# Last block's gamma and beta taken from another buffer, and the u term of the last four tiles moved from ScalarE and VectorE to TensorE

### What is the reference?

```python
shared_out = relu(h @ up_w) ** 2 @ down_w            # the "down" product
routed_out = ((h @ fc1_w) @ expert_w * rw) @ fc2_w    # added to it in the same product
ff  = shared_out + routed_out
y   = layernorm(ff) * ln_gamma + ln_beta
out = x2 + layernorm(y)                               # no gamma and beta here
```

```
out = x2 + c5 * u + c7 + c6 * gamma + c4 * beta       # c4..c7: one number for each row
```

### What was edited?

For block 15, `post` reads gamma and beta from `gbf[1]`, and `copies` no longer loads `gbp` for it. In the last form, ScalarE no longer makes c5 * u + c7. It makes two diagonal matrices for each tile, the identity times the high (bf16) part of c5 and the identity times the low part. TensorE adds diagonal times u to the banks that hold c6 * gamma + c4 * beta, so a chunk is 12 matmuls of 512 columns and not 4. VectorE makes one pass over a chunk: PSUM + c7 + x2. Two small VectorE operations, for the high and the low part of c5, are new ahead of the others.

```diff
@@ the tiles
-    wtail = [bF(o, 2048) for o in E_W]
+    udiag = bB(E_W[0], 1024).rearrange("p (t h c) -> p t h c", t=4, h=2)
+    c5h = bB(E_CROW + 2112, 4)
+    c5l = bF(E_CROW + 2128, 4)
@@ TensorE, the chunks
             for j in range(4):
                 cs = slice(pc * 2048 + j * 512, pc * 2048 + (j + 1) * 512)
-                it = te.matmul(pbf[4 * (c % 2) + j], crow[:, t * 128 : (t + 1) * 128], gb4[:, cs],
-                               start=True, stop=True)
+                te.matmul(pbf[4 * (c % 2) + j], crow[:, t * 128 : (t + 1) * 128], gb4[:, cs],
+                          start=True, stop=False)
+            for h in range(2):
+                if pc == 0:
+                    te.wait_ge(sem["tw"], 2 * t + h + 1)
+                if c == 0 and h == 0:
+                    te.wait_ge(sem["ut"], 32)
+                for j in range(4):
+                    it = te.matmul(pbf[4 * (c % 2) + j], udiag[:, t, h], utail[:, 4 * pc + j, t],
+                                   start=False, stop=(h == 1))
             it.then_inc(sem["tq"], 1)
@@ ScalarE, copies(f)
+            if f == 15:
+                return
             se.wait_ge(sem["gbc"], 32)
             se.wait_ge(sem["pd"], f)
             for w in range(2):
@@ ScalarE, after coef_rstd(1)
-        se.wait_ge(sem["ut"], 32)
-        for c in range(8):
-            t, pc = c // 2, c % 2
-            if c >= 2:
-                se.wait_ge(sem["tb"], c - 1)
-            se.activation(wtail[c % 2].rearrange("p (f c) -> p f c", f=4), utail[:, 4 * pc : 4 * pc + 4, t], AF.Identity,
-                          bias=cf[7][:, t : t + 1], scale=cf[5][:, t : t + 1]).then_inc(sem["tw"], 1)
+        for t in range(4):
+            se.activation(udiag[:, t, 0], id_bf, AF.Identity, scale=cf[5][:, t : t + 1]).then_inc(sem["tw"], 1)
+            if t == 0:
+                se.wait_ge(sem["tb"], 2)
+            se.activation(udiag[:, t, 1], id_bf, AF.Identity, scale=c5l[:, t : t + 1]).then_inc(sem["tw"], 1)
@@ VectorE, post(f, n)
+            gb = gbp if f < 15 else gbf[1]
...
-                    ve.wait_ge(sem["gbs"], 32 * f + 32)
+                    if f < 15:
+                        ve.wait_ge(sem["gbs"], 32 * f + 32)
+                    else:
+                        ve.wait_ge(fg[1], 128)
...            (gbp[:, 0] and gbp[:, w] become gb[:, 0] and gb[:, w])
@@ VectorE, after coefs_d(1)
+        ve.tensor_copy(c5h, cf[5]).then_inc(sem["tb"], 1)
+        ve.wait_ge(sem["tb"], 1)
+        ve.tensor_tensor(c5l, cf[5], c5h, ALU.subtract).then_inc(sem["tb"], 1)
@@ VectorE, the chunks
-            ve.wait_ge(sem["tw"], c + 1)
-            ve.tensor_tensor(xc, xc, wtail[c % 2], ALU.add).then_inc(sem["tb"], 1)
             ve.wait_ge(sem["tq"], c + 1)
-            ve.wait_ge(sem["tb"], c + 1)
             b0 = 2048 * (c % 2)
-            ve.tensor_tensor(xc, xc, ps8[:, b0 : b0 + 2048], ALU.add).then_inc(sem["to"], 1)
+            ve.scalar_tensor_tensor(xc, ps8[:, b0 : b0 + 2048], cf[7][:, t : t + 1], xc, ALU.add, ALU.add).then_inc(
+                sem["to"], 1)
```

More of the change, by code:

```diff
@@ L1829, in post @@
                 ve.scalar_tensor_tensor(u_tile(f, t).rearrange("p (o c) -> p o c", o=2), ff_tile(t), 1.0,
-                                        gbp[:, 0].rearrange("p (o c) -> p o c", o=2), ALU.mult, ALU.mult,
+                                        gb[:, 0].rearrange("p (o c) -> p o c", o=2), ALU.mult, ALU.mult,
                                         accum_out=part[:, 2, t, fb : fb + 1]).then_inc(sem["du"], 1)
@@ L1836, in post @@
                     ve.wait_ge(sem["ds"], 7 * f + n - 12)
-                it = ve.scalar_tensor_tensor(junk, u_tile(f, t), 1.0, gbp[:, w], ALU.mult, ALU.mult,
+                it = ve.scalar_tensor_tensor(junk, u_tile(f, t), 1.0, gb[:, w], ALU.mult, ALU.mult,
                                              accum_out=part[:, 4 + w, t, fb : fb + 1])
```

### What did one profiled run look like?

One profiled execution on the slowest core, in us unless ns is written; L12 is line 12 of the kernel. 1 busy time (PEld: TensorE's weight loads), 2 busy tenths in 40 slices (PEclk: granted clock), 3 DMA queues, 4 the chain that ended last, 5 costly groups with the idle time before them and its releaser, 6 DMA issues.

```text
span 3141.8 us, 56000 instructions; the slowest of 8 cores (3108.9 to 3141.8 us)
## 1 busy us (share of the span) xinstructions
PE 2954.2 (94%) x21030; PEld 2003.6 (64%) x21030; DVE 2039.8 (65%) x3202; ACT 1087.9 (35%) x1763; POOL 411.1 (13%) x780
## 2 busy tenths in 40 slices
PE   3899999998899999999999999999999999999992
PEld 2788888744344444444444444478888877888881
DVE  6888888734466431454444444477777797788977
ACT  4777777654461000123222322301212212222313
POOL 0111111200001111111111111111111111111110
PEclk8899999999998999999999999999999999999995
DMA  7899999999886899788898999889999978888984
GB/s 239 129 159 158 159 155 157 149 128 153 225 245 121 126 133 149 133 142 147 136 143 140 154 151 154 144 269 204 226 234 199 247 247 195 224 224 245 242 279 188
DMA packets 160789, 569.80 MB, mean 181 GB/s; under 512 B 19169, under 2 KB 45569, under 8 KB 152834
## 3 DMA queue, kind: packets, MB, share of 16 engines
q0 software_dynamic: 101760, 414.34, 73.2%
q1 hardware_dynamic: 50698, 139.60, 13.9%
q10 hardware_dynamic: 8064, 12.28, 2.1%
HBM read 773.84 MB, written 132.14 MB: 288 GB/s over the span
## 4 chain that ended last, share of the span: by engine, by line
PE 78%; DMA 11%; DVE 6%; issue 3%; ACT 1%; ACTq 0%; SPq 0%; DVEq 0%; POOL 0%; POOLq 0%
PE ps L818 29%; PE ps L1056 24%; PE ps L919 12%; PE ps L983 3%; DMA pool<-downbf 3%; PE ps L1027 2%; PE ps L750 2%; DMA pool<-wconv 2%; DMA pool<-projw 1%; DMA moesp<-pool 1%; DMA pool<-bk 1%; DMA pool<-moesp 1%; PE ps L807 1%; PE ps L738 1%; DMA pool<-usp 1%
## 5 line engine op out<-in xcount | busy, mean ns | idle before, releaser
L1056 PE MATMUL ps<-pool 128*128 128x256 bf16 x8960 | 985.7, 273 | 27.5 <-DVE pool L1755 27.5
L1056 PEld LDWEIGHTS ps<-pool 128*128 128x128 bf16 x8960 | 876.5, 98 | 136.7 <-issue 32.9
L818 PE MATMUL ps<-pool 128*128 128x512 bf16 x4368 | 944.0, 379 | 1.2 <-DVE pool L1626 0.8
L818 PEld LDWEIGHTS ps<-pool 128*128 128x128 bf16 x4368 | 427.0, 98 | 517.1 <-issue 4.0
L919 PE MATMUL ps<-pool 128*128 128x256 bf16 x4608 | 506.7, 273 | 4.6 <-DVE pool L1450 3.5
L919 PEld LDWEIGHTS ps<-pool 128*128 128x128 bf16 x4608 | 451.8, 98 | 59.3 <-issue 6.0
L1749 DVE TENSOR_TENSOR pool<-pool 128x1024 bf16<-128x1024 bf16 x320 | 220.8, 690 | 170.8 <-PE ps L1056 117.7
L1260 ACT ACTIVATE pool<-ps 128x512 f32<-128x512 f32 x156 | 92.9, 597 | 536.9 <-PE ps L818 336.3
L700 POOL DMA_DIRECT2D pool<-downbf x260 | 137.3, 528 | 701.4 <-PE ps L1056 644.5
L1755 DVE TENSOR_TENSOR pool<-pool 128x1024 bf16<-128x1024 bf16 x320 | 219.2, 685 | 8.6 <-DMA downbf<-pool 8.2
L1265 ACT ACTIVATE ps<-ps 128x512 f32<-128x512 f32 x128 | 74.5, 582 | 296.0 <-DVE ps L1671 122.5
(11 more groups left out here) (234 smaller groups left out, 2937.0 us busy)
## 6 DMA issues: line engine op xcount, KB each, us to landing
pool<-downbf POOLq DMA_DIRECT2D x260, 512.0 KB, 9.5
pool<-wconv POOLq DMA_DIRECT2D x144, 512.0 KB, 11.9
pool<-upw POOLq DMA_DIRECT2D x128, 512.0 KB, 12.3
downbf<-downw POOLq DMA_DIRECT2D x118, 512.0 KB, 13.0
pool<-xpad SPq DMA_DIRECT2D x16, 2048.0 KB, 11.3
pool<-downw POOLq DMA_DIRECT2D x60, 512.0 KB, 11.1
pool<-fc1w POOLq DMA_DIRECT2D x32, 512.0 KB, 11.0
x2sp<-pool SPq DMA_DIRECT2D x8, 2048.0 KB, 9.1
```

What stands on the lines that cost most here:

```text
L818: it = te.matmul(pbf[pair_bank(j, i)], w[:, k * 128 : (k + 1) * 128], x[:, k * 512 : (k + 1) * 512], start=(k == 0), stop=(k == 15))
L1056: it = te.matmul(pbf[down_bank(f, i)][:, p * 256 : (p + 1) * 256], dfm7[:, 2 * gr + a, fi, p * 128 : (p + 1) * 128], b[:, a, bi], start=(g ...
```

### What were the times without the change?

| | before |
|---|---|
| time, median of 3 runs | 3123.54 us (3121.06 to 3124.5) |
| profiled execution: its time | 3142.88 us |
| profiled execution: span of the slowest core | 3141.8 us |
| spans of the other cores | 3108.9 to 3129.6 us |
| last product of the last block, end on the slowest core | about 3068.0 us |
| coefficients start (L1863) | 3090.98 us |
| first chunk's product starts (L1078) | 3101.15 us |
| TensorE busy over the span | 2954.2 us (94%) |
| VectorE busy | 2039.8 us (65%) |
| ScalarE busy | 1087.9 us (35%) |

### What did the forecast say?

Two stretches were taken to bound the kernel's end: VectorE's wait for gamma and beta, then the chunks. 8.5 - 0.5 + 8 = 16 us off 3123.5 gave about 3108 us, range 3101 to 3118.

### Faster or slower?

The kernel now needs 0.52% less time.

The changed kernel takes 3106.86 us (median of 6 runs, 3101.08 to 3114.01) where the kernel before takes 3124.02 us. The ratio is 0.9948, 95% interval 0.9932 to 0.9965, which is 16.2 us off, with 11 to 21 us in the interval. (One of the six runs of before lasted 3455 us in a disturbed state of the chip; the ratio leaves it out.) The profiled execution took 3108.57 us, its slowest core spans 3107.5 us and the others 3080.7 to 3101.5 us.

What follows compares the result with a forecast made beforehand.

Steps and rivals of the forecast that it cites:

- VectorE's 9.24 us of idle time goes, and ScalarE then sets the end, so the coefficients start 8.5 us earlier: Last block's sums before the coefficients: VectorE no longer waits for gamma and beta; coefficients start near 3082.5 instead of 3090.98.
- Nothing runs beside the end of the kernel: End of the kernel: no other work runs there, so each microsecond saved there is saved of the whole.
- The two new small operations cost 0.5 us: First stretch, up to the coefficients: the two new small operations give back 0.5 us of the 8.5 us gained.
- 12 matmuls take 5.2 us at 1.2 GHz, the clock rises, then they take 2.6: Chunks: TensorE needs 5.2 us for the first, about 3.5 for the second, 2.6 for each of the others.
- The stretch: First product to last add: 26.6 us expected, including a last pass of 2.3, where 36.7 passed; 8 taken off.
- The clock rises because TensorE is busy without a gap: Chunks: gapless TensorE work raises the clock from 0.50 to 2.4 GHz, as within one or two stretches early in the kernel.
- that case: Chunks: clock stays at 0.50, costing about 5 us more; with ScalarE's sums delayed, about 3127 us; slower given 0.02.
- Stores become tight and may add up to 6 us: Chunk stores: 1 MB each 2.6 us is 400 GB/s, ceiling near 415; at 300 GB/s they would add 6 us.

### Why was the prediction right?

It named 3108 us in a range of 3101 to 3118, and 3106.86 was measured. The main cause of the 16 us is twofold, and each half was run alone. With gamma and beta of the last block taken from a buffer that was already filled, and nothing else changed, the tail (all that follows the last block's last copy out of PSUM, mean over the cores) went from 75.0 to 64.4 us; with only u's term moved to TensorE it went to 67.7 us; with both, to 56.7 us.

- **VectorE's 9.24 us of idle time goes, and ScalarE then sets the end, so the coefficients start 8.5 us earlier.** Right, also in its size. VectorE starts 3.7 us after the last copy instead of 13.0 on the core that the forecast was made from, and ScalarE's four last sums hold the coefficients 1.0 us longer: 9.3 - 1.0 = 8.3 us. Read over all cores it is 10.5 us, as others waited up to 17.3 us, but the three cores that end last in that execution, and so bear on the time, waited 13.0 to 14.1. The forecast was made from the slowest core and so had the wait that matters; the steps of its sum are those of that core.
- **Nothing runs beside the end of the kernel.** Not so for the kernel before: the loads of the last three tiles of x2, 6 MB, ran beside the load of gamma and beta. With them held back, that load took 5.78 us and not 13.31, and the tail 66.5 us and not 75.0. The forecast did not rest on it, as the new source needs no load; but 8.5 of the 10.6 us that this part of the change takes off the tail go with that order alone.
- **The two new small operations cost 0.5 us.** They cost 0.35.
- **12 matmuls take 5.2 us at 1.2 GHz, the clock rises, then they take 2.6.** Right in kind, and 5.34 us at the lower level. At the higher level a chunk takes 2.80 us and not 2.6: I halved the low level's time, and the chunk comes to 0.233 us a matmul, not 0.217. On three of the cores the second chunk was slow throughout, where I had 3.5. The stretch was put at 26.6 us and measured 28.4 (27.2 to 30.2). This term was mis-sized by 1.9 us.
- **The clock rises because TensorE is busy without a gap.** The outcome was right, the reason incomplete. It was drawn from a rise early in the kernel, where all the matmuls recorded from 100 to 112 us (80 of them) work over 128 rows; a third of a chunk's work over 4. With the low diagonal's four matmuls left out, TensorE was gapless too, at 0.50 for all eight chunks, and the stretch took 31.6 us, more than with all twelve. With the 4-row product left out instead, again eight matmuls a chunk, the clock rose after 3 to 5 us and the stretch took 22.0 us. So the rows of the matmuls matter beside the time at work; of the change's twelve, four have only 4 rows, and with them the clock did rise. Had it not, 8 x 5.34 + 2.35 = 45 us would have stood against the 36.7 of before, and the chunks would have cost 8 us more than before. The prediction gave that case about 5, where its own 5.2 us a chunk gives 7.
- **Stores become tight and may add up to 6 us.** They did not: the end comes 4.2 us after the last add, and came 4.0 before. Chunks of 2.80 us ask for 375 GB/s, and stretches show 354 to 389. It was not far: with chunks of 2.30 us (the 4-row product left out) the end comes 6.0 to 8.0 us after the last add. The prediction took off 8 us for the whole stretch where 36.7 - 26.6 gives 10.1, to leave room for the stores. These 2.1 us made up for the chunks' 1.9.

So two steps were off by 2 us in opposite directions, and the sum of 16 owes its closeness in part to luck.

### What carries over to other kernels?

When a small load that everything waits for is issued behind large ones that nobody needs yet, look first at the order: holding back 6 MB of loads took the wait after the last copy from 15.2 to 6.8 us, and taking the values from a buffer that already held them took it to 3.7. Moving elementwise work to TensorE near an idle stretch is a bet on the clock: price it at both levels (5.34 and 2.80 us a chunk here), and count which of its matmuls fill the array's rows, as fewer matmuls can be slower (31.6 us for all chunks with 8 matmuls each, half of them over 4 rows, against 28.4 with 12 each, a third over 4 rows). Read a change of half a per cent from the part of the timeline that it touches, on every core, and then ask what the core that ends last gains.

### What did the runs show of the hardware?

- TensorE without a gap for 28 us stayed at 1.2 GHz on all eight cores when half of its matmuls had 4 rows, and reached 2.4 GHz some 3 to 5 us after the start, again on all eight, when all had 128 (one execution each). The Trainium skill, "TensorE: Matmul & The Clock Gate", section "What's actually happening", says that the gate is set by how busy TensorE has been; with busy read as time at work, the first of these two runs does not agree with it, and the measurement decides.
- The clock fell some 2 us after TensorE was back at work, following a gap of about 3 us with 0.4 us of work in it and no idle time longer than 1.84 us; with the gap filled it did not fall.
- Two loads of 128 KB, each of which reads one row of 1 KB for all 128 partitions, took 5.78 us from the issue of the second to the landing, at a DMA share of 0.12 to 0.18, and 13.31 us with x2's loads beside it.
- With the 4-row product left out, each of the eight cores stored its last 8.4 MB at 350 to 381 GB/s; how far the cores stored at the same moment is not shown. The Trainium skill, "DMA: Bandwidth & Descriptors", section "Specifications", has a limit of about 358 GB/s a core for HBM; seven of the eight cores agree within 3%. The eighth, at 381, and stretches of 4 us at up to 428 lie above it, and there the measurement decides.
